# Moving one half block's 16 gathered maxima from the last NOT half block into the first AND block

### Which function is being tuned?

```python
# e: (2048, 8, 1024) rows gathered from 8 tables by ids
x_not = jnp.take(field_vectors, not_idx, axis=1)             # not_idx = [2, 3]
t = jnp.tanh(jax.nn.relu(x_not @ Wn1 + bn1) @ Wn2 + bn2)
iv = field_vectors.at[:, not_idx, :].set(t)

def pair_fuse(pairs, W1, b1, W2, b2):
    v = jnp.concatenate([jnp.take(iv, pairs[:, 0], axis=1), jnp.take(iv, pairs[:, 1], axis=1)], axis=-1)
    return jax.nn.relu(v @ W1 + b1) @ W2 + b2
and_out = pair_fuse(and_pairs, Wa1, ba1, Wa2, ba2)           # [[0, 1], [2, 3]]
or_out = pair_fuse(or_pairs, Wo1, bo1, Wo2, bo2)             # [[4, 5]]
...
sum_res = and_out.sum(axis=1) + or_out.sum(axis=1) + jnp.einsum('bfh,f->bh', iv, remaining)
z = sum_res / count
h = jnp.maximum(jnp.concatenate([z, dense_ctx], axis=1) @ W_top1 + b_top1, 0.0)
h = jnp.maximum(h @ W_top2 + b_top2, 0.0)
y = h @ W_top3
```

### What does the change do?

The last NOT half block (`final`) gathers no tiles for maxima and takes none. Its 16 gathers (`look_late`) and maxima (`see_late`) run in the first AND block, spread over the groups by `LATE_AT`, with the two halves of the accumulator `acc` as buffers. The scales of all blocks but the last are worked out in the final half block, and those of the last block in the first AND block (`late_ask`, `late_scales`); ScalarE waits for these (`late_scaled`) before it writes `acc`. The helpers `scales_from` and `pair_scales` move up in the file and take a range of blocks. In the final half block the second four splits come one group earlier (`SECOND_AT`), the first two weight slices are loaded before the second transposes, and the next two after the second and the fourth of them.

```diff
-SECOND_AT = (2, 3, 4, 5)
+SECOND_AT = (1, 2, 3, 4)
+LATE = SEEN // NOTS
+LATE_AT = [(0,), (1,), (2, 3), (4,), (5,), (6, 7), (8,), (9,), (10, 11), (12,), (13,), (14, 15), (), (), (), ()]
+LATE_ASK, LATE_KNOWN = 12, 13
...
-            sp.wait_ge(staged, 2 * BLOCKS)
+            sp.wait_ge(staged, 2 * BLOCKS + 1)
             sp.wait_ge(rem_ready, 17)
             sp.dma_start(idx[:, 0:TILES, C_REM:COLS], rem_rows.rearrange("p (t c) -> p t c", c=F + NOTS)).then_inc(rem_ready, 16)
             job_load(last, 2)
-            for t in range(RT - 1):
+            for t in range(RT):
                 turn_next(last, 1, t)
             job_store(last, 2)
             job_load(last, 3)
-            turn_next(last, 1, RT - 1)
             sp.wait_ge(job_stored, 16 * (1 + KT))
+            first_slice(0)
+            first_slice(1)
             for t in range(RT):
-                first_slice(t)
                 turn(not_halves[t], turned_not[t], R0_AND - RT + t, 1, t)
+                if t in (1, RT - 1):
+                    first_slice(2 + t // 2)
...
+                if last:
+                    pool.tensor_copy(late_idx[:, :, :], idx[:, TILES - RT // NOTS:TILES, C_ALL:C_ALL + F]).then_inc(staged, 1)
+                hold(staged, i * 2 + (3 if last else 2))
...
+                    final = last and j == 1
...
+                    if final:
+                        next_rows(0)
+                        over_partitions(X_JOB, 1, asked + 1, i, 3 * NOTS)
+                        for t in range(1, RT):
+                            next_rows(t)
+                        for s in range(2):
+                            hold(t_stored[s], 16 * (1 + NOTS * RT // 2))
+                        for t in range(RT):
+                            first_fresh(t)
+                        over_partitions(X_JOB + 1, 1, asked + 2, i, 3 * NOTS)
+                        continue
...
-            over_partitions(X_PREV, 1, 5 + 3 * NOTS * BLOCKS)
...
+            def look_late(k):
+                if k >= 2:
+                    hold(late_done, k - 1)
+                gather(acc_rows[:, k % 2, :], table, ALL_ROWS - 1,
+                       late_idx[:, k // F, k % F:k % F + 1]).then_inc(late_in[k % 2], 16)
+
+            def and_block(i, late=False):
...
+                if late:
+                    look_late(0)
...
+                    if late and k + 1 < len(LATE_AT):
+                        for n in LATE_AT[k + 1]:
+                            look_late(n)
+                    if late and k == LATE_ASK:
+                        over_partitions(X_PREV, 1, 5 + 3 * NOTS * BLOCKS)
+
+            and_block(0, late=True)
+            with pool.Fori(1, BLOCKS) as i:
+                and_block(i)
...
+                act.wait_ge(late_scaled, 1)
...
+                        for k in () if final else SEEN_FIRST[m]:
...
+                        if m == RT and final:
+                            step(V.memset(col(x_max, BLOCKS), 1.0))
+                            step(V.tensor_copy(col(x_max, BLOCKS + 1), col(x_max, 1)))
+                            scales_from(x_up, x_down, x_max)
...
+                            for k in () if final else SEEN_SECOND[n]:
                                 see(i, j * (SEEN // NOTS) + k)
-                            if n == (2 if final else 0):
-                                job_max(2 * j + 1)
                             if final and n in SECOND_AT:
                                 t = SECOND_AT.index(n)
                                 take(not_halves[t], not_rows[:, t, :], col(up, U_FIRST), R0_AND - RT + t)
+                            if n == (2 if final else 0):
+                                job_max(2 * j + 1)
+                            if final and n == 5:
+                                pair_scales(X_BA1, 0, AND_PAIRS, S_A1, U_FA)
+                                dve.sem_inc(scaled, 1)
...
+                            if final and n == 7:
+                                rem_scales()
+                                dve.sem_inc(scaled, 1)
...
+                    if final:
+                        continue
...
-            dve.sem_inc(max_asked, 1)
-            dve.wait_ge(max_known, 5 + 3 * NOTS * BLOCKS)
-            step(V.tensor_copy(col(x_max, BLOCKS), col(all_max, X_PREV)))
-            step(V.tensor_copy(col(x_max, BLOCKS + 1), col(x_max, 1)))
...
+            def see_late(k):
+
+                dve.wait_ge(late_in[k % 2], 16 * (k // 2 + 1))
+                largest(col(piece, k) if k < LATE - 1 else col(field_run, 1), acc_rows[:, k % 2, :]).then_inc(late_done, 1)
+
+            def late_ask():
+
+                dve.wait_ge(late_done, LATE)
+                step(V.tensor_reduce(col(field_run, 0), piece[:, 0:LATE - 1], AX.X, ALU.max))
+                step(V.tensor_tensor(col(field_run, 0), col(field_run, 0), col(field_run, 1), ALU.max))
+                step(V.tensor_tensor(col(part_max, X_PREV), col(part_max, X_PREV), col(field_run, 0), ALU.max))
+                dve.sem_inc(max_asked, 1)
+
+            def late_scales():
+
+                dve.wait_ge(max_known, 5 + 3 * NOTS * BLOCKS)
+                step(V.tensor_copy(col(x_max, BLOCKS), col(all_max, X_PREV)))
+                scales_from(x_up, x_down, x_max, BLOCKS, BLOCKS + 1)
+                pair_scales(X_BA1, 0, AND_PAIRS, S_A1, U_FA, BLOCKS, BLOCKS + 1)
+                rem_scales(BLOCKS, BLOCKS + 1)
+                dve.sem_inc(late_scaled, 1)
+
+            def and_block(i, late=False):
...
+                        if late:
+                            for n in LATE_AT[q]:
+                                see_late(n)
+                            if q == LATE_ASK:
+                                late_ask()
+                            if q == LATE_KNOWN:
+                                late_scales()
...
+            and_block(0, late=True)
+            with dve.Fori(1, BLOCKS) as i:
+                and_block(i)
...
```

More of the change, by code:

```diff
@@ L173, in build @@
         stage = sb("stage", [P, 2, RT, COLS], i32)
+        late_idx = sb("late_idx", [P, RT // NOTS, F], i32)
         part_max = sb("part_max", [P, 14])
@@ L265, in build @@
         seen_done = sem("seen_done")
+        late_in = [sem(f"late_in{s}") for s in range(2)]
+        late_done, late_scaled = sem("late_done"), sem("late_scaled")
         part_in = [sem(f"part_in{s}") for s in range(2)]
@@ L503, in not_block @@
                 pool.tensor_copy(stage[:, 1, :, :], idx[:, bass.ds(i * RT + RT, RT), :]).then_inc(staged, 1)
-                hold(staged, i * 2 + 2)
+                if last:
+                    pool.tensor_copy(late_idx[:, :, :], idx[:, TILES - RT // NOTS:TILES, C_ALL:C_ALL + F]).then_inc(staged, 1)
+                hold(staged, i * 2 + (3 if last else 2))
                 for j in range(NOTS):
                     asked = 5 + 3 * j
+                    final = last and j == 1
                     def look(k):
@@ L537, in not_block @@
                         over_partitions(X_ROW + 1, 2, asked + 2, i, 3 * NOTS)
-                    elif not last:
+                    else:
                         over_partitions(X_ROW, 1, asked + 2, i, 3 * NOTS)
[L540 to L558, removed]
+                    for t in range(RT - 1):
+                        next_rows(t)
+                        if t < 2:
+                            look(5 + t)
+                    over_partitions(X_JOB + 1, 1, asked + 3, i, 3 * NOTS)
+                    next_rows(RT - 1)
+                    at = 7
+                    if last:
                         for s in range(2):
@@ L562, in not_block @@
                             first_fresh(t)
-                            look(7 + t)
-                    for k in range(7 + ((RT, 2)[j] if last else 0), SEEN // NOTS):
+                            look(at)
+                            at += 1
+                    for k in range(at, SEEN // NOTS):
                         look(k)
@@ L588, in add_part @@
                        stage[:, 0, t, C_REM + f:C_REM + f + 1]).then_inc(part_in[p % 2], 16)
-            with pool.Fori(0, BLOCKS) as i:
+            def look_late(k):
[4 more added lines that the diff above has]
+            def and_block(i, late=False):
                 hold(taken, i * R_AND + R0_AND)
@@ L594, in _ @@
                 pool.tensor_copy(stage[:, 1, :, :], idx[:, bass.ds(i * RT + RT, RT), :]).then_inc(staged, 1)
-                hold(staged, i * 2 + (2 * BLOCKS + 2))
+                hold(staged, i * 2 + (2 * BLOCKS + 3))
                 def place(n):
@@ L628, in _ @@
                 pool.tensor_copy(stage[:, 1, :, :], idx[:, bass.ds(i * RT + RT, RT), :]).then_inc(staged, 1)
-                hold(staged, i * 2 + (4 * BLOCKS + 2))
+                hold(staged, i * 2 + (4 * BLOCKS + 3))
                 for n in range(2 * RT):
@@ L1346, in part, with scales_from, pair_scales, rem_scales @@
                                        op0=ALU.mult, op1=ALU.add).then_inc(part_done, 1)
+            def scales_from(up_to, down_to, value, a=0, b=EACH):
```

(33 more changed lines are left out.)

### What did one profiled run look like?

The page is one execution under the profiler, slowest core; times in us unless marked ns, Lnnn a source line. Parts: engine busy times, 40 slices in busy tenths (PEclk is TensorE's granted clock), DMA queues, the critical chain, the costliest instruction groups (busy, mean ns, idle before and its releaser), DMA issues.

```text
span 2142.6 us, 25983 instructions
## 1 busy us (share of the span) xinstructions
PE 2075.6 (97%) x9184; PEld 929.5 (43%) x9184; DVE 1022.6 (48%) x1299; ACT 543.3 (25%) x642; POOL 640.7 (30%) x601
## 2 busy tenths in 40 slices
PE   8998999999999997989999999999999999999999
PEld 3443444444444443434444444444444444444444
DVE  8756646757666535357356534735652111211112
ACT  3642313313223211222132122212212112111112
POOL 0113322233222321544365345536431110101101
PEclk9999999999999998999999999999999999999999
DMA  8457576486575798677487467738866540815406
GB/s 339 113 154 204 189 216 196 148 243 197 178 203 190 235 171 248 183 154 158 108 165 161 79 144 156 164 101 175 206 198 222 98 112 20 170 39 98 111 20 108
DMA packets 417176, 341.37 MB, mean 159 GB/s; under 512 B 363560, under 2 KB 363944, under 8 KB 409148
## 3 DMA queue, kind: packets, MB, share of 16 engines
q1 hardware_dynamic: 333180, 169.43, 35.6%
q0 software_dynamic: 78336, 146.97, 23.8%
q10 hardware_dynamic: 5568, 23.76, 3.0%
HBM read 348.26 MB, written 50.43 MB: 186 GB/s over the span
## 4 chain that ended last, share of the span: by engine, by line
PE 57%; DMA 22%; DVE 10%; issue 7%; ACT 2%; POOL 1%; SPq 0%; POOLq 0%; DVEq 0%; ACTq 0%
PE mm L649 51%; DMA side<-in_table,stage 10%; DMA rows<-in_table,stage 6%; PE mm L663 4%; DMA Wt<-t_rows,stage 3%; DVE piece L1192 3%; DVE part_max L1192 1%; PE tl L781 1%; DVE few L1192 1%; DMA Wt<-in_table,stage 1%; DVE X L1374 1%; DMA X<-in_w2ta 1%; DVE Wt L1345 1%; DMA X<-halves 1%; DVE Hb L1328 0%
## 5 line engine op out<-in xcount | busy, mean ns | idle before, releaser
L649 PE MATMUL mm<-X,W 128*128 128x512 f16 x5952 | 1294.6, 380 | 18.8 <-DMA X<-halves 9.6
L649 PEld LDWEIGHTS mm<-X,W 128*128 128x128 f16 x5952 | 582.7, 98 | 730.3 <-issue 31.3
L649 PE MATMUL mm<-W,Hb 128*128 128x512 f16 x1536 | 341.7, 385 | 26.1 <-ACT acc L953 15.8
L469 POOL DMA_INDIRECT rows<-in_table,stage x160 | 174.5, 1090 | 438.2 <-DVE X L1287 160.6
L649 PEld LDWEIGHTS mm<-W,Hb 128*128 128x128 f16 x1536 | 151.2, 99 | 215.2 <-ACT acc L953 17.7
L1328 DVE TENSOR_TENSOR Hb<-tmp,Hb 128x512 f16<-128x512 f32 x128 | 88.3, 691 | 297.3 <-ACT tmp L1034 281.5
L469 POOL DMA_INDIRECT side<-in_table,stage x128 | 150.5, 1176 | 235.4 <-DVE piece L1192 195.5
L649 PE MATMUL mm<-Hb,Fw 128*128 128x512 f16 x768 | 169.2, 379 | 1.1 <-DVE Hb L1508 1.1
L1192 DVE TENSOR_REDUCE piece<-side 128x1 f32<-128x1024 f32 x56 | 68.2, 1219 | 191.2 <-DMA side<-in_table,stage 190.9
L1345 DVE SCALAR_TENSOR_TENSOR Wt<-rows,few,Wt 128x1024 f32<-128x1024 f32 x80 | 102.6, 1283 | 97.2 <-DMA rows<-in_table,stage 94.5
L953 ACT ACTIVATE acc<-mm 128x512 f32<-128x512 f32 x64 | 38.2, 597 | 390.1 <-DVE mm L1415 390.1
(11 more groups left out here) (192 smaller groups left out, 1381.8 us busy)
## 6 DMA issues: line engine op xcount, KB each, us to landing
X<-in_pair_w SPq DMA_DIRECT2D x16, 1024.0 KB, 9.7
pair_split<-X SPq DMA_DIRECT2D x16, 1024.0 KB
t_rows<-acc ACTq DMA_DIRECT2D x32, 512.0 KB
W<-pair_split SPq DMA_DIRECT2D x16, 1024.0 KB, 8.5
W<-in_wn SPq DMA_DIRECT2D x2, 4096.0 KB, 19.5
Wt<-b_row POOLq DMA_DIRECT2D x16, 512.0 KB
rem_split<-rows SPq DMA_DIRECT2D x12, 512.0 KB, 5.2
X<-in_w2ta SPq DMA_DIRECT2D x8, 512.0 KB, 13.2
```

The lines of the kernel that those rows point to most:

```text
L469: return pool.indirect_dma_start(dst, None, source, bass.IndirectOffsetOnAxis(ap=index, axis=0), bounds_check=bound, oob_is_err=False)
L649: last = pe.matmul(bank, a(pa), b(pb), start=(n == 0), stop=(n == 3 * len(pairs) - 1 and not more))
```

### How long did it take before?

| | |
|---|---|
| time, median of 3 | 2141.01 us (2124.56 to 2148.34) |
| the profiled execution's own time | 2144.35 us |
| its span | 2142.6 us |
| TensorE (PE) busy | 2075.6 us, 97% |
| VectorE (DVE) busy | 1022.6 us, 48% |
| GpSimd (POOL) busy | 640.7 us, 30% |
| ScalarE (ACT) busy | 543.3 us, 25% |
| the core's 16 DMA engines | 341.37 MB moved, 159 GB/s on the mean |

### Faster or slower?

Run time went up by 0.7%.

| | before | changed |
|---|---|---|
| time, median of 20 | 2147.10 us (2124.56 to 2179.57) | 2156.72 us (2140.91 to 2174.55) |
| ratio to before | | 1.007, 95% interval 1.0043 to 1.0097 |
| span of the profiled execution | 2142.6 us | 2160.0 us |
| start of the last NOT half block's first group | 726.12 us | 740.26 us |
| from there to the second pair's resumption | 210.1 us | 196.0 us |

The kernel is slower by 0.7%. The ratio and its interval leave out executions in a slower state, so 1.007 is not the ratio of the two medians, which is 1.0045. In the two traces the 17.4 us of the spans fall into four parts: 14.1 us lost ahead of the last NOT half block, where the program text of both is the same but for one copy of indices on GpSimd (0.19 us); 14.0 us won up to the second pair; 20.4 us lost behind it; 3.1 us won in the rest.

What follows compares the result with a forecast made beforehand. TensorE was taken to bound the kernel, with the second pair held by GpSimd's chain: 830 + 78.4 + 14 = 922, 14 us earlier, so 2141 - 14 = 2127 us. Predicted 2126 us, range 2104 to 2146.

Steps and rivals of the forecast that it cites:

- That TensorE idled in the half block for the maxima's gathers: Last NOT half block: TensorE stops 11.61 and 6.33 us because ScalarE waits for VectorE, whose maximum waits for its gather.
- The half groups: Last NOT half block: without those gathers and maxima, the half groups get through by about 845 us instead of 874.
- That the second pair waits for GpSimd's chain of pair gathers, and resumes 14 us earlier against the half block: First AND block: the second pair starts when GpSimd's gathers, splits and transposes have run, at 922 us instead of 936.2.
- its two terms: GpSimd's chain: start moves from 857.8 to about 830, held by second transposes; its 78.4 us grow by 14 us.
- That the other half of the late gathers would be covered by the second pair's groups: First AND block: late gathers outside GpSimd's chain fall where the second pair's 83 us of TensorE groups cover them.
- The price was figured by bytes: GpSimd's chain: six late gathers move 0.5 MB each at 179 GB/s, up to 17 us; put down as 14 us.
- The strongest way to the other side: First AND block: late gathers, waited for in order, stretch the chain 40 us and delay next rows: about 2155 us.
- The base: Whole kernel: the time before the change, taken as 2141 us, from which the 14 us gain was subtracted.

### Why was the prediction wrong?

The prediction was 2126 us, a gain of 14 us from 2141; the kernel became 0.7% slower (medians of 2147.10 and 2156.72 us). The cause is that the 16 late gathers and maxima cost more in the first AND block than the last NOT half block gains by losing them. From the first group of that half block to the first group of the second AND block TensorE took 310.2 us before (309.0 in a second trace), 316.6 us changed, and 275.3 us with the late gathers and maxima left out altogether: 34.9 us won, 41.3 us lost.

- **That TensorE idled in the half block for the maxima's gathers** was right. With them gone its second layer and half groups ran without a wait, where there had been waits of 11.61 and 6.33 us, and the wait of 2.55 us ahead of the first pair's last groups went too. The change also reordered the splits and the weight loads there, and no run parts the two. The half groups (the first four groups of the first pair, taken in two halves) were to be through 119 us behind the half block's first group; that was too early, as their 41.6 us behind the second layer already end 124 us behind it, and 124.5 us was measured.
- **That the second pair waits for GpSimd's chain of pair gathers, and resumes 14 us earlier against the half block** was right in its sum: 196.0 us behind the half block's first group, against 210.1. That the number came out is luck, for its two terms were both off, the one hiding the other. The chain started 95.5 us behind that group (forecast: 104, measured before: 131.5), held by the last store and not by the second transposes; and it took 100 us, not 92. Not half of the late gathers but 11 of the 16 fell into it, and it was 22 us longer than before, not 14.
- **That the other half of the late gathers would be covered by the second pair's groups** is the step that failed: it put the cost there at nothing, and 20.4 us were lost there. From the resumption of the second pair to the next block's first group TensorE took 120.6 us against 100.2. VectorE's steps, one for each of TensorE's groups, took 12.2 us each there (seven from its split at 948.45 to the one at 1033.89), against 9.9 before; a group of TensorE's takes 10.4. So VectorE fell behind, and TensorE waited 9.49 and 6.31 us for the last hidden rows, and ran part of the top groups, which multiply these rows, at the lower clock (96 matmuls in 24.8 us, 21.1 in the next block). With the late gathers and maxima left out one wait of 4.42 us stood there.
- **The price was figured by bytes** (0.5 MB each at 179 GB/s), and bytes were the wrong measure. With all 16 gathers pointed at masked rows, so that they moved nothing, the stretch fell only 4.0 us, to 312.6. A larger share than that of the bytes lies in the order of GpSimd's stream. It idled 51.5 us ahead of seven late gathers, waiting for VectorE's maximum of the same step, and the next step's pair rows stood behind that wait; ScalarE's wait for pair rows rose from 106.8 to 150.8 us. With the late gathers moved behind the pair rows the same work took 303.7 us, 12.9 us less.
- **The 41.3 us divide so**: the maxima alone cost 4.8 us (stretch 280.1 us), the gathers alone, none of them waiting for VectorE, 21.0 us (296.3 us); the 15.5 us that are left arise only with both, where each engine waits for the other. Moving the gathers behind the pair rows did away with 12.9 us, about as much; that these are the same microseconds is not shown, as the move brought a new wait of its own (34.7 us of VectorE for the rows of the remaining fields, 2.7 before the move). That the 21.0 us are GpSimd's issue, 16 times 1.29 us, fits but wasn't shown apart from the bytes.
- **The strongest way to the other side**, as the prediction named it, was that the late gathers, waited for in order by GpSimd and VectorE, stretch the chain by 40 us and delay the next block's rows: about 2155 us. Its mechanism is what the runs show, and the late work's 41.3 us are its size, though only 22 us fell into the chain and the rest behind it, and the part behind the stretch ran no slower (1103.2 us against 1106.3). It was held for the less likely case. That 2155 lies so near 2156.72 is partly luck.
- **The base** of the sum, 2141 us, was the median of three executions. Over 20 the kernel before took 2147.10 us, above the upper end of the predicted range (2146), so 6 of the 31 us that the prediction missed by are not the change's.

The Trainium skill (Perfetto Trace Analysis, Optimization Strategy) says to look in the gaps of the engine that is to be made faster for what blocks it, and then to "determine how to make those dependencies start sooner, or complete faster". Both halves show in this trace: the chain started 36 us sooner but took 22 us longer, and the 14 us left were lost again behind it.

What stays open: the stretch explains 6.4 us in the trace pair (7.6 against the second trace of before), while the medians differ by 9.6 us and the interval of the ratio means 9 to 21 us. With the late work left out the whole time fell by 42.8 us and the stretch by 34.9; the rest is not explained. Single executions of the kernel before lie up to 55 us apart. Each stretch but that of the kernel before is read from one trace, and its two traces differ by 1.3 us, so the smaller differences (4.0 and 4.8 us) are rough. The 14.1 us by which the traces differ ahead of the half block are no cost of the change: with the same text there, the half block began at 719 to 727 us in five altered kernels.

### What carries over to other kernels?

Work that is moved into the slack of another stage must be placed by the streams it enters, not by the share of busy time or the bytes: ask what stands behind it in each engine's order, and whether it waits there for an engine that in turn waits for what stands behind. A gather whose buffer is freed by the consumer of the same step takes away the lead that the issuing engine had (here GpSimd idled 51.5 us ahead of seven such gathers). Price a side job by leaving it out in the new place (here 41.3 us) before believing what its removal from the old place gives (34.9 us).

### What did the runs show of the hardware?

A gather whose indices are all out of bounds, and so moves nothing, holds GpSimd as long as one that moves 0.5 MB: 990 ns on the median with all 16 late gathers out of bounds, 989 ns with four of them so, and 0.30 us to the next in both. Only the landing is shorter, 2.9 us on the median against 4.5. That nothing moves shows in the traffic: in the 158 us that begin 102 us behind the half block's first group it was 125 GB/s against 163, 6.0 MB less, where the 12 gathers of 0.5 MB are 6 MB. The Trainium skill (Perfetto Trace Analysis, DMA Instruction — SWDGE (GPSIMD)) says that the profile's end of such an instruction is when its descriptors are generated, not when the data has moved; the trace agrees, as the length of these instructions did not change with the bytes.
